# State space recurrence of a hybrid block: 16 states by 8 channels in a tile, in place of 128 channels of one state

### What does this kernel compute?

```python
def _ssm_dir(xs, conv_w, conv_b, xproj_w, dt_w, dt_b, A_log, D_skip):
    xc = jax.nn.silu(_causal_depthwise_conv(xs, conv_w, conv_b))       # (b, t, 512)
    x_dbl = xc @ xproj_w
    dt, B_ssm, C_ssm = jnp.split(x_dbl, [DT_RANK, DT_RANK + D_STATE], axis=-1)
    dt = jax.nn.softplus(dt @ dt_w + dt_b)
    A = -jnp.exp(A_log)                                                # (512, 16)
    dA = jnp.exp(dt[..., None] * A)
    dBu = dt[..., None] * B_ssm[:, :, None, :] * xc[..., None]
    def step(h, inp):
        dAt, dBut, ct = inp
        h = dAt * h + dBut
        y = jnp.einsum('bdn,bn->bd', h, ct)
        return (h, y)
    _, ys = jax.lax.scan(step, h0, (dA, dBu, C_ssm))                   # over t, from zero
    return jnp.moveaxis(ys, 0, 1) + xc * D_skip
# once on x, once on x reversed in t with its own weights; both are joined and go through merge_w
```

### What does the change do?

A tile of the recurrence now holds 16 states x 8 channels on its 128 partitions. B and C of a batch and direction are therefore the same for all its tiles and are loaded once per direction (`bt`, `ct`). What differs by tile is dt and u = dt * xc: both are stored to memory per channel block, and for each unit spread back with each channel's row repeated over 16 partitions, by four loads of 256 KB per unit (two for dt, two for u). The sum over states is a matmul with a 128 x 32 matrix of ones and zeros into one of four groups of 32 PSUM partitions; the four matmuls of two units go to the four groups, and a sum is issued once for two units. The adding of states on GpSimd and the reset of dt at the sequence's edge are gone; the rates A are turned into the new order once; dt and u are made one or two units earlier within the channel block. `VISITS` stays.

```diff
@@ -42,8 +42,11 @@
 NU = NP * NQ
 NK = B * NU
 NG = B * NP
-SLOTS, BS, CS = 4, 2, 3
-ADDED, SHARED = range(21, 43), tuple(range(15, NU, 2))
+SLOTS, US, RS = 4, 2, 3
+CT = P // DS
+QG = P // L
+ND = 2 * B
+SHARED = tuple(range(15, NU, 2))
 
 YB = 2
 SB = (3, 4, 5, 6, 7)
...
@@ -265,8 +267,10 @@
         ycat = area(2 * DT, T, start=0)
         soft = area(4, T)
         zt = soft[:, 3]
-        dt, u, xcr = area(2, T), area(2, T), area(2, T)
-        rows_b, rows_c = [area(2, T) for _ in range(BS)], [area(2, T) for _ in range(CS)]
+        dt, u = soft[:, 0], soft[:, 1]
+        xcr = area(2, T)
+        rows_u, rows_dt = [area(2, T) for _ in range(US)], [area(2, T) for _ in range(RS)]
+        bt, ct = area(2, T), area(2, T)
         dBu = [area(2, T) for _ in range(SLOTS)]
 
         at_xT = place[0]
...
@@ -313,6 +317,7 @@
         kept_zs = scratch("kept_zs", (B, P, DT, T))
         kept_xc = scratch("kept_xc", (B, 2, P, DT, T))
         kept_z = scratch("kept_z", (B, 2, P, DT, T))
+        kept_dt, kept_u = scratch("kept_dt", (NG, P, T)), scratch("kept_u", (NG, P, T))
 
         s_fold, s_mid, s_w = sem("fold_weights_loaded"), sem("front_weights_loaded"), sem("weights_loaded")
         s_xin, s_out = sem("x_loaded"), sem("out_stored")
...
@@ -379,7 +387,7 @@
                 (w_x[:, s], d["xproj_w" + e].rearrange("(a p) n -> p a n", p=P)),
                 (w_dt[:, s], d["dt_w" + e]),
                 (b_dt[:, s], col(d["dt_b" + e], P)),
-                (a_log[:, s].rearrange("p (a n) -> p a n", n=DS), d["A_log" + e].rearrange("(a p) n -> p a n", p=P)),
+                (a_log[DT * DS * s:DT * DS * s + DT * DS], d["A_log" + e].rearrange("(a c) n -> a (c n)", c=CT)),
                 (d_skip[:, s], col(d["D_skip" + e], P)),
             ]
         FOLD, MID, LOADED = 16 * len(fold_loads), 16 * len(mid_loads), 16 * len(loads)
...
@@ -411,9 +419,17 @@
             p, q = divmod(k, NQ)
             return b, p, q, p // DT, p % DT
 
-        def added(K):
-
-            return K < NK - NU and K % NU in ADDED
+        def row_block(q, e):
+
+            return QG * ((2 * q + e) % QG) + q // 2
+
+        def last_of(gd):
+
+            return (gd + 1) * DT * NQ - 1
+
+        def summed(K):
+
+            return E.at("summed", K // 2)
 
         def shared(K):
 
...
@@ -541,36 +557,61 @@
                 sp.wait_ge(s_kept_xc[s], 16 * (b + 1))
                 sp.dma_start(xcr[:, g % 2], kept_xc[b, s, :, m]).then_inc(s_xcr[g % 2], 16)
 
-            def spread_b(K):
-                b, p, q, s, m = unit(K)
-                if m == 0 and q == 0:
-                    sp.wait_ge(s_rows[s], 16 * (b + 1))
-                if K >= BS:
-                    sp.wait_ge(G.sem, G.at("dBu", K - BS))
-                rows = rows_bc[b, s, 2 * q:2 * q + 2]
-                sp.dma_start(rows_b[K % BS], rows.unsqueeze(0).to_broadcast([P, 2, T])).then_inc(s_b[K % BS], 16)
-
-            def spread_c(K):
-                b, p, q, s, m = unit(K)
-                if m == 0 and q == 0:
-                    sp.wait_ge(s_rows[s], 16 * (b + 1))
-                if K >= CS and shared(K - CS):
-                    sp.wait_ge(V.sem, V.at("hc", K - CS, 0))
-                    sp.wait_ge(G.sem, G.at("hc", K - CS))
-                elif K >= CS:
-                    sp.wait_ge(V.sem, V.at("hc", K - CS, 1))
-                rows = rows_bc[b, s, DS + 2 * q:DS + 2 * q + 2]
-                sp.dma_start(rows_c[K % CS], rows.unsqueeze(0).to_broadcast([P, 2, T])).then_inc(s_c[K % CS], 16)
+            def store_dt(g):
+                sp.wait_ge(G.sem, G.at("dt", g))
+                sp.dma_start(kept_dt[g], dt).then_inc(s_kept_dt, 16)
+
+            def store_u(g):
+                sp.wait_ge(G.sem, G.at("u", g))
+                sp.dma_start(kept_u[g], u).then_inc(s_kept_u, 16)
+
+            def over_states(kept, q, e):
+
+                r = CT * row_block(q, e)
+                return kept[r:r + CT].unsqueeze(0).to_broadcast([DS, CT, T])
+
+            def spread_u(K):
+                g, q = divmod(K, NQ)
+                if q == 0:
+                    sp.wait_ge(s_kept_u, 16 * (g + 1))
+                if K >= US:
+                    sp.wait_ge(G.sem, G.at("dBu", K - US))
+                for e in range(2):
+                    sp.dma_start(rows_u[K % US][:, e], over_states(kept_u[g], q, e)).then_inc(s_u[K % US], 16)
+
+            def spread_dt(K):
+                g, q = divmod(K, NQ)
+                if q == 0:
+                    sp.wait_ge(s_kept_dt, 16 * (g + 1))
+                if K >= RS:
+                    sp.wait_ge(A.sem, A.at("dA", K - RS, 1))
+                for e in range(2):
+                    sp.dma_start(rows_dt[K % RS][:, e], over_states(kept_dt[g], q, e)).then_inc(s_dt[K % RS], 16)
+
+            def load_states(gd):
+                b, s = divmod(gd, 2)
+                sp.wait_ge(s_rows[s], 16 * (b + 1))
+                if gd >= 2:
+                    sp.wait_ge(G.sem, G.at("dBu", last_of(gd - 2)))
+                sp.dma_start(bt[:, gd % 2], rows_bc[b, s, 0:DS].unsqueeze(1).to_broadcast([DS, CT, T])
+                             ).then_inc(s_bt[gd % 2], 16)
+                if gd >= 2:
+                    sp.wait_ge(V.sem, V.at("hc", last_of(gd - 2), 1))
+                sp.dma_start(ct[:, gd % 2], rows_bc[b, s, DS:2 * DS].unsqueeze(1).to_broadcast([DS, CT, T])
+                             ).then_inc(s_ct[gd % 2], 16)
 
             drain(beside(None, 0))
             load_xc(0)
-            for K in range(BS):
-                spread_b(K)
-            for K in range(CS):
-                spread_c(K)
-            for K in range(BS, BS + 2):
-                spread_b(K)
+            load_states(0)
+            store_dt(0)
+            for K in range(RS):
+                spread_dt(K)
+            store_u(0)
+            for K in range(US):
+                spread_u(K)
             load_z(1)
+            for K in range(US, US + 2):
+                spread_u(K)
             for b in range(B):
                 visits = pace(b)
                 side = beside(b - 1 if b >= 1 else None, b + 1 if b + 1 < B else None)
...
@@ -578,14 +619,19 @@
                     K = b * NU + k
                     g, q = divmod(K, NQ)
                     advance(side, visits[2 * k])
-                    if K + BS + 2 < NK:
-                        spread_b(K + BS + 2)
-                    if K + CS < NK:
-                        spread_c(K + CS)
+                    if K + RS < NK:
+                        spread_dt(K + RS)
+                    if K + US + 2 < NK:
+                        spread_u(K + US + 2)
                     if q == 0 and g + 1 < NG:
                         load_xc(g + 1)
+                    if g + 1 < NG and q == 3:
+                        store_dt(g + 1)
+                        store_u(g + 1)
                     if q == NQ - 2 and g + 2 < NG:
                         load_z(g + 2)
+                    if K % (DT * NQ) == DT * NQ - 4 and K + 4 < NK:
+                        load_states((K + 4) // (DT * NQ))
                     if K == NK - NU + EARLY_MERGE[0]:
                         last_loads()
                     advance(side, visits[2 * k + 1])
...
@@ -849,7 +896,11 @@
                             ).then_inc(V.sem, V.mark("heads_of"))
             v.wait_ge(E.sem, E.at("mt17"))
             v.tensor_copy(mt17, psum[0:17, 0, 0:HD]).then_inc(V.sem, V.mark("mt17"))
-            v.wait_ge(V.sem, V.at("heads_of"))
+            v.tensor_reduce(channel_of, ident[:, :].rearrange("p (n c) -> p c n", c=CT), AX.X, ALU.max
+                            ).then_inc(V.sem, V.mark("channel_of"))
+            v.wait_ge(V.sem, V.at("channel_of"))
+            v.tensor_copy(w_sum[:, :].rearrange("p (o x) -> p o x", x=L + CT)[:, :, 0:CT],
+                          channel_of.unsqueeze(1).to_broadcast([P, QG, CT])).then_inc(V.sem, V.mark("w_sum"))
             for w in range(2):
                 v.wait_ge(E.sem, E.at("rep", w))
                 v.tensor_tensor(bd[w], psum[:, 1 + 6 * w, 0:2 * L].unsqueeze(1).to_broadcast([P, HPC, 2 * L]),
...
@@ -899,10 +952,10 @@
                                              ALU.mult, ALU.add).then_inc(V.sem, V.mark("scan", K, e))
                     advance(side, visits[2 * k])
                     for e in range(1 if shared(K) else 2):
-                        if e == 0:
-                            v.wait_ge(s_c[K % CS], 16 * (K // CS + 1))
+                        if e == 0 and K % (DT * NQ) == 0:
+                            v.wait_ge(s_ct[gd % 2], 16 * (gd // 2 + 1))
                         v.wait_ge(V.sem, V.at("scan", K, e))
-                        v.tensor_tensor(dBu[K % SLOTS][:, e], psum[:, e], rows_c[K % CS][:, e], ALU.mult
+                        v.tensor_tensor(dBu[K % SLOTS][:, e], psum[:, e], ct[:, gd % 2], ALU.mult
                                         ).then_inc(V.sem, V.mark("hc", K, e))
                     if q == 0 and g >= 1:
                         make_ycat(g - 1)
...
```

(118 more changed lines are left out.)

1 line of the change is left out of this document (removed).

### Where does the old version spend its time?

One profiled execution on the slowest core, in us unless ns is written; L12 is line 12 of the kernel. 1 busy time (PEld: TensorE's weight loads), 2 busy tenths in 40 slices (PEclk: granted clock), 3 DMA queues, 4 the chain that ended last, 5 costly groups with the idle time before them and its releaser, 6 DMA issues.

```text
span 3871.0 us, 40155 instructions
## 1 busy us (share of the span) xinstructions
PE 3293.6 (85%) x12758; PEld 1732.7 (45%) x12758; DVE 2992.3 (77%) x4258; ACT 1993.1 (51%) x3811; POOL 2135.9 (55%) x1333
## 2 busy tenths in 40 slices
PE   7877988798888988889888998989888898888676
PEld 4543543355434554355443454435543455435223
DVE  5356788787887778877897878878788777887886
ACT  2543756346563465545654466534656346553442
POOL 2016565556654666546745476455655466554782
PEclk9988989999999999999999999989999999999989
DMA  3006436644465444734547344564446444373771
GB/s 92 1 40 220 153 136 236 221 148 150 148 235 183 155 160 150 276 121 162 183 140 263 131 151 160 186 220 147 148 144 234 175 157 163 133 272 129 272 276 38
DMA packets 203666, 649.28 MB, mean 168 GB/s; under 512 B 34237, under 2 KB 45504, under 8 KB 197312
## 3 DMA queue, kind: packets, MB, share of 16 engines
q1 hardware_dynamic: 203456, 646.72, 48.7%
HBM read 595.26 MB, written 51.38 MB: 167 GB/s over the span
## 4 chain that ended last, share of the span: by engine, by line
PE 40%; DVE 14%; POOL 13%; issue 11%; ACT 3%; DMA 2%; POOLq 0%; SPq 0%; DVEq 0%; ACTq 0%
PE banks L1352 19%; PE banks L1621 8%; POOL sb_arena L1034 6%; PE banks L1392 5%; DVE banks L898 4%; PE banks L1357 3%; DVE sb_arena L905 2%; POOL sb_arena L1045 2%; PE banks L1366 2%; DVE sb_arena L809 2%; DMA sb_arena<-rows_bc 2%; POOL sb_arena L969 1%; PE banks L1544 1%; ACT banks L1319 1%; ACT sb_arena L1088 1%
## 5 line engine op out<-in xcount | busy, mean ns | idle before, releaser
L1034 POOL TENSOR_TENSOR sb_arena<-sb_arena 128x1024 f32<-128x1024 f32 x512 | 1204.5, 2354 | 369.0 <-DMA sb_arena<-rows_bc 185.0
L898 DVE TENSOR_TENSOR_SCAN banks<-banks,sb_arena 128x512 f32<-128x512 f32 x999 | 1170.3, 1216 | 154.8 <-ACT banks L1319 105.6
L1319 ACT ACTIVATE banks<-sb_arena,sb_neg_a 128x512 f32<-128x512 f32 x1024 | 665.2, 682 | 1064.9 <-DVE sb_arena L905 1059.1
L1621 PE MATMUL banks<-sb_arena,sb_ident 128*128 128x512 f32 x1740 | 899.2, 636 | 274.2 <-DVE sb_arena L905 148.0
L905 DVE TENSOR_TENSOR sb_arena<-banks,sb_arena 128x512 f32<-128x512 f32 x999 | 636.3, 677 | 12.4 <-DMA sb_arena<-rows_bc 12.2
L1621 PEld LDWEIGHTS banks<-sb_arena,sb_ident 128*128 128x128 f32 x1740 | 324.8, 199 | 683.7 <-DVE sb_arena L905 257.9
L1088 ACT ACTIVATE sb_arena<-banks 128x512 f32<-128x512 f32 (+2 forms) x720 | 359.5, 515 | 511.3 <-PE banks L1357 396.7
L1357 PE MATMUL banks<-sb_ident,sb_arena 128*128 128x128 f32 (+1 forms) x2082 | 341.3, 286 | 208.8 <-POOL sb_arena L939 95.5
L1357 PEld LDWEIGHTS banks<-sb_ident,sb_arena 128*128 128x128 f32 (+1 forms) x2082 | 241.6, 144 | 420.4 <-ACT sb_arena L1088 142.5
L763 DVE TENSOR_REDUCE sb_nmax<-banks 128x1 f32<-128x512 f32 (+3 forms) x352 | 223.8, 636 | 254.4 <-PE banks L1547 253.6
L1544 PE MATMUL banks<-sb_arena 128*128 128x384 f32 (+3 forms) x1024 | 353.1, 454 | 1.9 <-POOL sb_arena L956 1.9
(11 more groups left out here) (130 smaller groups left out, 4100.2 us busy)
## 6 DMA issues: line engine op xcount, KB each, us to landing
sb_arena<-rows_bc SPq DMA_DIRECT2D x1024, 512.0 KB, 4.5
kept_xc<-sb_arena SPq DMA_DIRECT2D x16, 1024.0 KB, 4.8
kept_z<-sb_arena SPq DMA_DIRECT2D x16, 1024.0 KB, 8.8
sb_arena<-kept_xc SPq DMA_DIRECT2D x64, 256.0 KB, 5.4
sb_arena<-kept_z SPq DMA_DIRECT2D x63, 256.0 KB, 4.6
kept_zs<-sb_arena SPq DMA_DIRECT2D x8, 1024.0 KB, 6.5
sb_arena<-kept_zs SPq DMA_DIRECT2D x8, 1024.0 KB, 7.9
sb_xin<-in_x SPq DMA_DIRECT2D x8, 512.0 KB, 6.0
```

The lines of the kernel that those rows point to most:

```text
L898: v.tensor_tensor_scan(products if e == 1 and shared(K) else factors, factors, products, 0.0, ALU.mult, ALU.add).then_inc(V.sem, V.mark("s ...
L1034: nc.gpsimd.tensor_tensor(dBu[K % SLOTS], u[:, p % 2].unsqueeze(1).to_broadcast([P, 2, T]), rows_b[K % BS], ALU.mult).then_inc(G.sem, G.ma ...
L1319: nc.scalar.activation(psum[:, e], dt[:, (K // NQ) % 2], ACT.Exp, scale=neg_a[:, s, m, 2 * q + e:2 * q + e + 1]).then_inc(A.sem, A.mark("d ...
L1621: mm = pe.matmul(psum[:, YB], ident[:, :], dBu[K % SLOTS][:, e], start=(q == 0 and e == 0), stop=(q == NQ - 1 and e == last))
```

### How fast was the old version?

| what | value |
|---|---|
| time, median of 3 (lowest, highest) | 3882.47 us (3879.74, 3884.9) |
| profiled execution: its own time, its span | 3872.9 us, 3871.0 us |
| busy: TensorE (matmul) | 3293.6 us, 85% |
| busy: VectorE | 2992.3 us, 77% |
| busy: GpSimd | 2135.9 us, 55% |
| busy: ScalarE | 1993.1 us, 51% |
| DMA: packets, volume, share of the 16 engines | 203456, 646.72 MB, 48.7% |
| granted TensorE clock, mean | 0.946 of full speed |
| chain of waits: TensorE, VectorE, GpSimd, ScalarE, DMA | 40%, 14%, 13%, 3%, 2% |
| of it the state sum L1621 | 8% |
| SyncE's queue waits at the B spread (L551) for the dBu product, at the C spread (L563) for the weighing by C | 1529.4 us, 1162.2 us |

### What happened to the run time?

The kernel now needs 5.6% more time.

The kernel takes 4095.18 us (median of 8; 4088.57 to 4113.52) against 3882.47 us before: a ratio of 1.0557, 95% interval 1.0539 to 1.0575, slower by 213 us. The profiled execution has a span of 4107.9 us.

A forecast was written before the change was run, and what follows sets the result against it. It took TensorE as full beside attention and, where little side work lies beside the recurrence, only the DMA engines as near full (0.88). Sum: 3882 - 200 - 10 + 75, about 3745 us, range 3630 to 3900.

The forecast's parts named there:

- the 210 us of gain: Whole kernel: 200 us from TensorE's lighter state sum plus 10 us from GpSimd's dropped adding.
- Summing once for two units makes the product wait a unit later for its buffer, which costs little: Product in the recurrence: its buffer is released a unit later; called a little cost, with no figure in the sum.
- A third of TensorE's relief: State sum on TensorE: some 570 us less work, of which a third, 200 us, was counted as time gained.
- The sum was to take 326 us: New state sum on TensorE: 2048 matmuls in 512 sets of four, at 636 ns a set, instead of 899.2 us.
- an existing group: Matmuls into 32 columns in the kernel before: 2560 of 277 ns, 709 us in sum, fill 183.2 us.
- the sum's 8% of the chain of waits: State sum's share of the chain of waits: 310 us, of which two thirds would go, 200 us.
- The loads, priced at 75 us: Spreads in twice as many 2 KB packets: units take a tenth longer where DMA share is 0.88, about a fifth of the span.
- The way to the other side that was named: Spreads: 2 KB packets cost nearly as much as 4 KB; half the span grows 15%, 290 us, ending near 3960; slower 0.18.
- The round trip of dt and u within a channel block fits: Store of dt and u and the load back: claimed to fit into the two units left for them.
- VectorE's 2992.3 us were to stay: VectorE: scans, weighing by C, decay factors and products keep number and shape, so its 2992.3 us of work stay.
- GpSimd's adding of two states, priced at 10 us: Adding on GpSimd: 195.1 us, with 231.9 us of idle time before it, goes; counted as 10 us more gain.

### Why was the prediction wrong?

The prediction was 3745 us, in a range of 3630 to 3900; the kernel took 4095.18. The main cause of the slowdown is the order of issue: the sum of two units issued together after the second. With the sums of the changed kernel issued after each unit again, it took 3970.49 us, 125 of the 213 us less; and the kernel before with its identity sums issued in pairs took 4271.94 us, 390 more. But 3970 us is still slower than before and outside the range: a second step failed too, the 210 us of gain that were counted from the lighter TensorE and GpSimd. No run shows them.

- **"Summing once for two units makes the product wait a unit later for its buffer, which costs little": this step failed.** The forecast put it at nothing, without a reason. The product for a later unit needs a buffer that the sum releases. GpSimd's idle time on that wait went from 169 to 890 us. GpSimd works in order, so its other work stood behind the late products and their late loads (a reciprocal root 3.5 us after its input instead of 0.08, and VectorE idle for 4.77 us instead of 1.33). Beside the feed-forward layer eight units took 83.2 us, against 71.0 before and 73.6 with a sum after each unit.
- **A third of TensorE's relief was counted as time, 200 us: the relief was right in size, this step failed.** The sum was to take 326 us and took 346.0 instead of 899.2; that four matmuls into 32 columns overlap was rightly read off an existing group. The Trainium skill, in "TensorEngine Tiling (Array Packing)", section "Theoretical Speedup", gives up to 4x for a dimension of at most 32; the trace shows 899.2 / 346.0 = 2.6x for the whole sum, with 2048 matmuls in place of 1740. But 200 us of gain were counted from the sum's 8% of the chain of waits. A share of the chain tells where the time was spent, not what is freed when it shrinks. With a sum after each unit, which still takes 285 us off TensorE's sums, most of what was gained lay beside the attention (57.4 to 48.7 us for eight units), and a whole middle batch took 465.0 us against 459.9. With the loads also read from the B and C rows a middle batch took 462.1 us, and the kernel before with the same packets of 2 KB 462.5. The full relief together with a sum after each unit was not run.
- **The loads, priced at 75 us: the size came out near, by luck, for other reasons.** Packets of 2 KB in the kernel before cost 17 us, not 75. On top of that the new source made each packet slower, 111 ns against 92, worth 36 us (3934.17 us with the loads read from the B and C rows, 3970.49 from the stored dt and u, both with a sum after each unit), and the first store and load back delayed the recurrence by 21 us (first product at 326.50 us instead of 305.61), which the sum left out. It also left out that the decay factors, made from a resident dt before, now wait for a load: ScalarE waits 225.7 us for dt, and VectorE's scans wait 197.3 us for the factors instead of 105.6. The way to the other side that was named, packets of 2 KB nearly as slow as those of 4 KB, worth 290 us, is refuted: 103 against 190 ns, and 17 us.
- **The round trip of dt and u within a channel block fits: right.** With a sum after each unit the kernel took 3970.49 us, and 3964.85 when each block read the dt and u of the block before and so never waited for its own store.
- **VectorE's 2992.3 us were to stay:** the scans did, but it was busy for 3070.8 us, and for 3015.4 with a sum after each unit.
- **GpSimd's adding of two states, priced at 10 us:** its 195.1 us did go; no run prices it by itself.
- **The clock was left out.** It fell from 0.946 to 0.840, and to 0.54 where TensorE was busy for a third of the stretch. No run prices it: twice the keep-busy matmuls (bf16 matmuls of zeros in the side work), beside the sum after each unit, raised the mean only from 0.877 to 0.886 and cost 26 us.

Of the 213 us, 125 are the pairing, 36 the source of the loads, and 21 the start by the trace, of which 5 came back with the other source (first product at 320.59 instead of 325.25 us) and are not counted twice. Some 36 us stay open. If the smaller packets cost here the 17 us that they cost in the kernel before, about 20 are left, with the clock among their possible causes. Roughly, of the 350 us between forecast and result 125 are the pairing and 210 the gain that did not come; the loads and the start together were near the 75 us set down for them.

### What carries over to other kernels?

When work is batched to make it cheaper, look at who waits for its result: a sum that frees buffers is worth having early, and in an engine that works in order a late release stops everything behind the waiting instruction. Here the cheap, late sum (346 us of TensorE) lost by 125 us to the dear, early one (614 us). Before counting on a relieved engine, ask in each stretch what would limit next. Here the table of side-work steps per half unit was left as it was fitted to the old kernel; whether another table would pass the relief on was not tried.

### What did the runs show of the hardware?

- Four float32 matmuls into four groups of 32 columns overlap with 512 columns moving as they did with 128: 2048 of them filled 346.0 us at a mean of 754 ns each (1544 us in sum; the ends of matmuls are modelled).
- Some VectorE instructions that began during a GpSimd instruction ended within 0.06 us of its end: one on 128x4 numbers took 1.88 us instead of the usual 0.17. The excess was 61 us in the changed kernel, 34 us with a sum after each unit, and 7 us before.
- The time of a DMA load depended on what it read, at the same bytes, packets and count: 256 KB landed after 4.2 us from the B and C rows, 4.8 us from eight rows of the stored u, and 7.0 us from one row of it (mean packet 92, 111 and 128 ns). That the array had just been written is not the reason: rows stored a channel block earlier landed after 4.8 us too. The mechanism was not found.
- The DMA engines were full (share 0.97 to 1.00) at 245 to 257 GB/s from 3790 to 3990 us, in the last batch of the changed kernel; before, a share of 0.88 went with 307 GB/s.
